# Row fetches by SyncE beside GpSimd's gathers, and a loop of sixteen batches in a graph-convolution kernel

**Profile.** How to read it: one execution, slowest core, us unless ns; L and a number is a source line. 1 busy time by engine, 2 the same in 40 slices (tenths; PEclk the granted TensorE clock), 3 DMA queues, 4 the chain that set the end, 5 groups by cost and what they waited for, 6 DMA issues and landing times.

```text
span 3472.6 us, 97071 instructions
## 1 busy us (share of the span) xinstructions
PE 3175.6 (91%) x24279; PEld 1959.2 (56%) x24279; DVE 3217.5 (93%) x8262; ACT 2712.0 (78%) x9783; POOL 2599.1 (75%) x2741
## 2 busy tenths in 40 slices
PE   5999999999999999999999999999999999999997
PEld 3665555555555555555555555555555555555554
DVE  7999999999999999999999999999999999999997
ACT  5888877777777777777777777777777777777776
POOL 7777777777777777777777777777777777777774
PEclk9999999999999999999999999999999999999998
DMA  4112111111111111111111111111111111111121
GB/s 115 35 34 38 34 35 34 34 34 34 34 33 32 34 34 34 34 34 34 34 34 34 34 34 34 34 34 34 34 34 34 34 32 33 34 34 34 34 34 40
DMA packets 205705, 126.54 MB, mean 36 GB/s; under 512 B 107664, under 2 KB 180181, under 8 KB 205269
## 3 DMA queue, kind: packets, MB, share of 16 engines
q0 software_dynamic: 87584, 45.02, 10.8%
q1 hardware_dynamic: 118100, 81.30, 8.8%
HBM read 124.49 MB, written 1.60 MB: 36 GB/s over the span
## 4 chain that ended last, share of the span: by engine, by line
PE 26%; DVE 23%; POOL 18%; issue 16%; DMA 13%; DVEq 2%; POOLq 1%; ACT 1%; SPq 0%; ACTq 0%
POOL rows L410 18%; DMA rows<-x_rows_dram,src_slot 11%; PE pick_ps L473 10%; PE w_ps L443 6%; DVE prod L804 5%; PE win_ps L456 5%; DVE prod L794 5%; DVE win_sum L895 3%; PE w_ps L437 2%; DVE prod_s L782 2%; DVE sum_s L811 2%; PE hid_ps L428 2%; DVE inputs L789 1%; DMA src_slot<-src_dram 1%; DVE masks L841 1%
## 5 line engine op out<-in xcount | busy, mean ns | idle before, releaser
L410 POOL DMA_INDIRECT rows<-x_rows_dram,src_slot x2737 | 2598.9, 950 | 839.9 <-issue 731.9
L589 ACT ACTIVATE inputs<-rows,sh_slot 128x32 f32<-128x32 f32 x3125 | 747.6, 310 | 700.1 <-DMA rows<-x_rows_dram,src_slot 630.9
L473 PE MATMUL pick_ps<-x_high,masks 128*128 128x384 f32 (+1 forms) x3104 | 1143.9, 369 | 0.0
L473 PE MATMUL pick_ps<-x_low,masks 128*128 128x384 f32 (+1 forms) x3104 | 1057.6, 341 | 0.0
L456 PE MATMUL win_ps<-prod,onehot 128*32 128x360 f32 x6250 | 636.7, 477 | 226.5 <-issue 145.9
L443 PE MATMUL w_ps<-w_sb,hidden 64*128 64x256 f32 x6250 | 808.0, 378 | 0.3 <-ACT hidden L577 0.3
L473 PEld LDWEIGHTS pick_ps<-x_high,masks 128*128 128x128 f32 x3104 | 582.7, 188 | 281.3 <-issue 278.8
L794 DVE TENSOR_TENSOR prod<-w_ps,inputs 128x768 f32<-128x768 f32 (+1 forms) x782 | 739.4, 945 | 0.0
L597 ACT ACTIVATE dist<-cst,dst_sb 128x32 f32<-128x32 f32 x3125 | 737.3, 308 | 0.4 <-issue 0.4
L443 PEld LDWEIGHTS w_ps<-w_sb,hidden 64*128 64x128 f32 x6250 | 605.2, 190 | 61.9 <-ACT hidden L577 0.8
L473 PEld LDWEIGHTS pick_ps<-x_low,masks 128*128 128x128 f32 x3104 | 585.0, 188 | 2.2
(11 more groups left out here) (71 smaller groups left out, 2216.2 us busy)
## 6 DMA issues: line engine op xcount, KB each, us to landing
feat_slot<-feat_dram SPq DMA_DIRECT2D x196, 256.0 KB
rows<-x_rows_dram,src_slot POOLq DMA_INDIRECT x2737
node_slot<-pick_keys_dram SPq DMA_DIRECT2D x195, 64.0 KB
sh_slot<-sh_dram SPq DMA_DIRECT2D x196, 32.0 KB
src_slot<-src_dram SPq DMA_DIRECT2D x196, 8.0 KB
y_sb<-x_table_dram SPq DMA_DIRECT2D x1, 1664.0 KB, 10.8
dst_sb<-dst_dram SPq DMA_DIRECT2D x1, 1568.0 KB, 6.9
first_sb<-dst_first_dram SPq DMA_DIRECT2D x1, 1568.0 KB, 10.4
```

The costliest lines, as they stand in the source:

```text
L410: pool.indirect_dma_start(out=rows[:, u, t, :], out_offset=None, in_=x_rows, in_offset=bass.IndirectOffsetOnAxis(ap=src_slot[u // LOAD][:, ...
L473: mm = pe.matmul(pick_ps[:, 0:some * ROW], masks[s][:, low, :], table[:, low, 0:some, :].rearrange("p h c -> p (h c)"), start=low == 0 and ...
L589: op = act.activation(inputs[:, u % 2, t, 0:ROW], rows[:, u, t, :], ACT.Copy, scale=sh_slot[u // LOAD][:, u % LOAD, t, 0:1])
```

**Timings so far.**

| | before |
|---|---|
| median of three runs, us | 3473.88 (3472.42 to 3474.99) |
| the profiled execution, us | 3474.55 |
| its span, us | 3472.6 |
| TensorE matmul busy, us | 3175.6 (91%) |
| VectorE busy, us | 3217.5 (93%) |
| ScalarE busy, us | 2712.0 (78%) |
| GpSimd busy, us | 2599.1 (75%) |
| granted TensorE clock over the span | 0.995 |
| moved by DMA | 126.54 MB, 36 GB/s |

**Reference program.**

```python
h = relu(edge_feat @ W1 + b1)                      # 400000 x 64
w = (h @ W2 + b2).reshape(e, 4, 8, 8)
s = node_attr[:, :8]
v = node_attr[:, 8:].reshape(n, 8, 3)
s_e, v_e = s[src], v[src]                          # the gather by source node
m0 = ALPHA * (einsum('ei,eio->eo', s_e * sh0, w_000) + C110 * einsum('eim,em,eio->eo', v_e, sh1, w_110))
m1 = ALPHA * (einsum('ei,em,eio->eom', s_e, sh1, w_011) + einsum('eim,eio->eom', v_e * sh0, w_101))
out0 = segment_sum(m0, dst) + SI_SCALE * (s @ si_w0)
out1 = segment_sum(m1, dst) + SI_SCALE * einsum('nim,io->nom', v, si_w1)
x = layernorm(x + concatenate([out0, out1]))
```

**Change tried.** The loop does sixteen batches a step, so `rows` has sixteen places, half-step loads cover eight batches, and the keys of the picks come four pairs at a time. In batch 8 of each step but the first, the fourth tile is no longer gathered by GpSimd: SyncE reads its 128 source indices from DRAM into registers, sixteen at a time, and issues 128 DMAs of one row each, 80 of them in the second half of the step before and 48 in the first half of the step. That is 48 tiles in all. ScalarE and VectorE wait for four more semaphores in that batch. SyncE's loads of source indices wait for `scaled` instead of for the gathers. In the setup, the first destinations of the windows are loaded once for two batches, the destinations in four parts, and the loads and the check of the destinations stand in another order.

```diff
-UNROLL = 8
+UNROLL = 16
 LOAD = UNROLL // 2
...
+SYNC_U = 8
+EARLY = 80
+LOT = 16
...
-        first_sb = sb("first_sb", [P, padded * TILES], I32)
+        first_sb = sb("first_sb", [P, padded // 2, TILES], I32)
...
+        fetched = [sem(f"fetched{q}") for q in range(TILES)]
...
+        def is_fetched(i, u):
+
+            return u == SYNC_U and (not isinstance(i, int) or i > 0)
+
         def landed(i, u, n):
 
+            if u == SYNC_U:
+                return 48 * i + 64
...
-            return tiles(u, last) - is_picked(i, u, last)
+            return tiles(u, last) - is_picked(i, u, last) - is_fetched(i, u)
...
+            def fetch(i, some):
+
+                for at in range(some.start, some.stop, LOT):
+                    sp.load(node_regs, sync_src[0:1, bass.ds(i * P + at, LOT)])
+                    if at == 0:
+                        sp.wait_ge(prods_done, UNROLL * (i - 1) + SYNC_U + 1)
+                    for k in range(LOT):
+                        node = sp.snap(node_regs[k], min_val=0, max_val=n_nodes - 1)
+                        sp.dma_start(rows[at + k:at + k + 1, SYNC_U, PICK_T, :],
+                                     x_rows[bass.ds(node, 1), :]).then_inc(fetched[(at + k) // NEAR], 16)
+
+            node_regs = [sp.alloc_register(f"node{k}") for k in range(LOT)]
 
             def step(i, first, more):
                 free_edges(UNROLL * i)
@@
                 sp.wait_ge(keys_found, PAIRS * i + 1)
-                load_nodes_of(PAIRS * i + 4, 1)
-                for u in (3, 1, 0, 2):
-                    sp.wait_ge(gathered[u], landed(i, u, TILES))
+                load_nodes_of(PAIRS * i + PAIRS // 2 + 2, 1)
+                if not first:
+                    fetch(i, range(EARLY, P))
+
+                sp.wait_ge(scaled, UNROLL * i + LOAD)
                 load_src(2 * i + 2, 0)
                 free_edges(UNROLL * i + LOAD)
                 load_edges(2 * i + 2, 0)
-                sp.wait_ge(keys_found, PAIRS * i + 3)
-                load_nodes_of(PAIRS * i + 6, 0)
+                sp.wait_ge(keys_found, PAIRS * i + PAIRS // 2 + 1)
+                load_nodes_of(PAIRS * i + PAIRS + 2, 0)
                 if more or tail > LOAD:
-                    for u in (7, 5, 6, 4):
-                        sp.wait_ge(gathered[u], landed(i, u, TILES))
+                    fetch(i + 1, range(EARLY))
+                    sp.wait_ge(scaled, UNROLL * (i + 1))
                     load_src(2 * i + 3, 1)
...
             if tail > LOAD:
+                fetch(n_iters - 1, range(EARLY, P))
                 free_edges(UNROLL * (n_iters - 1))
...
+                if is_fetched(i, u):
+                    for q in range(TILES):
+                        act.wait_ge(fetched[q], 16 * NEAR * i)
...
+                        if is_fetched(i, v):
+                            for q in range(TILES):
+                                dve.wait_ge(fetched[q], 16 * NEAR * i)
...
+    sync_src = src.reshape(batches, TILES * P)[SYNC_U::UNROLL, PICK_T * P:]
```

More of the change, by code:

```diff
@@ L91, in at_least, with build @@
         eng.wait_ge(sem, value)
-def build(nc, x_rows, x_cols, x_table, src, pick_keys, pick_src, dst, dst_first, first_cols, dst_rows, feat,
+def build(nc, x_rows, x_cols, x_table, src, sync_src, pick_keys, pick_src, dst, dst_first, first_cols, dst_rows, feat,
           sh, w1, b1,
@@ L99, in build @@
     padded = 2 * first_cols.shape[1]
+    n_groups = padded // 2 * TILES
     n_iters = -(-n_batches // UNROLL)
@@ L106, in build @@
     n_steps = quarter // NODE_STEP
-    assert n_iters >= 4 and n_steps >= 4 and tail == 6 and 2 <= last_tiles < 2 * TILES
+    assert n_iters >= 4 and n_steps >= 4 and tail % 2 == 0 and tail > LOAD and 2 <= last_tiles < 2 * TILES
     assert nodes_pad == QUARTERS * n_steps * NODE_STEP >= n_nodes + WINDOW
@@ L111, in build @@
     picks = n_pairs - 1 - FREE
-    assert UNROLL == 8 and pick_src.shape[1] == picks and picks == PAIRS * (n_iters - 1)
+    assert pick_src.shape[1] == picks and 3 <= tail // 2 - 2 < 3 + PAIRS // 2
     assert pick_keys.shape[1] == (PAIRS * n_iters + 1) * P
@@ L164, in build @@
         first_nodes = sb("first_nodes", [P, P], I16)
-        node_slot = [sb(f"node_slot{s}", [P, 2, P], I16) for s in range(2)]
+        node_slot = [sb(f"node_slot{s}", [P, PAIRS // 2, P], I16) for s in range(2)]
         key_row = [sb(f"key_row{s}", [P, P], I16) for s in range(2)]
@@ L199, in build @@
         consts_in = sem("consts_in")
-        dst_in = sem("dst_in")
+        dst_in = [sem(f"dst_in{k}") for k in range(CHECKS)]
+        first_in = sem("first_in")
         src_in = [sem(f"src_in{s}") for s in range(2)]
@@ L277, in tiles, with picks_in_pair @@
             return (last_tiles + 1 - u % 2) // 2 if is_last_pair(u, last) else TILES
+        def picks_in_pair(w, last):
+            return not last or w <= tail // 2 - 2
         def is_picked(i, u, last):
             return u % 2 == 1 and (not isinstance(i, int) or i > 0 or u // 2 >= FREE) and not is_last_pair(u, last)
+        def is_fetched(i, u):
+            return u == SYNC_U and (not isinstance(i, int) or i > 0)
         def landed(i, u, n):
+            if u == SYNC_U:
+                return 48 * i + 64
             if u % 2 == 0:
@@ L319, in _ @@
             load_src(0, 0)
[L320 to L325, removed]
+            for to, what in ((cst[:, :], consts), (self_w[:, :], self_in_w), (w1_sb[:, :], w1),
                              (b1_sb[:, :], b1), (w2_sb[:, :], w2), (b2_sb[:, :], b2)):
                 sp.dma_start(to, what).then_inc(consts_in, 16)
+            sp.dma_start(first_sb[:, :, :].rearrange("p q t -> p (q t)"), dst_first.broadcast_to([P, n_groups])
+                         ).then_inc(first_in, 16)
+            sp.dma_start(lane_first[:, :], first_cols).then_inc(first_in, 16)
+            for k in range(CHECKS):
+                part = slice(k * 2 * n_groups // CHECKS, (k + 1) * 2 * n_groups // CHECKS)
+                sp.dma_start(dst_sb[:, part], dst[:, part]).then_inc(dst_in[k], 16)
             load_edges(0, 0)
+            load_src(1, 1)
             sp.dma_start(x_rest, x_table).then_inc(table_in, 16)
-            for to, what in ((lane_key[:, :], lane_keys), (high_const[:, :], high_consts), (pick_nodes[:, :], pick_src)):
+            for to, what in ((lane_key[:, :], lane_keys), (high_const[:, :], high_consts),
+                             (pick_nodes[:, :], pick_src)):
                 sp.dma_start(to, what).then_inc(picks_in, 16)
@@ L337, in load_nodes_of @@
                 sp.dma_start(node_slot[s][:, :, :].rearrange("p k e -> p (k e)"),
-                             pick_keys[:, bass.ds((k - 1) * P, 2 * P)].broadcast_to([P, 2 * P])
+                             pick_keys[:, bass.ds((k - 1) * P, PAIRS // 2 * P)].broadcast_to([P, PAIRS // 2 * P])
                              ).then_inc(nodes_in[s], 16)
@@ L480, in pick_part @@
                 r, w = PAIRS * i + u // 2, u // 2
-                if u % 2 == 0 and (not first or w > 0) and (not last or w == 0):
+                if u % 2 == 0 and (not first or w > 0) and picks_in_pair(w + 1, last):
                     pick(r, w % 2, range(SOME_LOWS, LOWS))
-                if u % 2 == 1 and not last:
+                if u % 2 == 1 and picks_in_pair(w + 2, last):
                     pick(r + 1, (w + 1) % 2, range(0, SOME_LOWS))
@@ L525, in _ @@
             pe.wait_ge(zeroed, 4)
+            hidden_pair(0, 0)
             pe.wait_ge(bias_split, 7)
-            hidden_pair(0, 0)
             edge_weights(0, 0)
@@ L639, in step @@
                             one_hot(i, u)
-                        if not last and u % 2 == 0:
+                        if u % 2 == 0 and picks_in_pair(u // 2 + 2, last):
                             key_distances(PAIRS * i + u // 2 + 1, (u // 2 + 1) % 2)
-                        if not last and u % 2 == 1:
+                        if u % 2 == 1 and picks_in_pair(u // 2 + 2, last):
                             distant_masks(PAIRS * i + u // 2 + 1, (u // 2 + 1) % 2)
@@ L698, in _ @@
             dve.memset(acc[:, 0:nodes_pad // 2], 0.0).then_inc(acc_zeroed, 1)
-            dve.wait_ge(dst_in, 48)
             dve.wait_ge(consts_in, 16 * 6)
[L703 to L721, removed]
             def piece(k):
@@ L740, in _ @@
                                      op0=ALU.mult, op1=ALU.add).then_inc(bias_split, 1)
[L742 to L745, removed]
+            dve.wait_ge(first_in, 32)
+            dve.scalar_tensor_tensor(out=neg_place, in0=first_sb[:, :, 0], scalar=cst[:, C_LANE:C_LANE + 1],
+                                     in1=lane_first[:, :], op0=ALU.add, op1=ALU.subtract).then_inc(checked, 1)
+            pairs_each = padded // 2 // CHECKS
+            for k in range(CHECKS):
+                at, w = k * pairs_each, 2 * TILES * pairs_each
+                dve.wait_ge(dst_in[k], 16)
+                local, dst_of = (a[:, k * w:(k + 1) * w].rearrange("p (q b t) -> p b q t", b=2, t=TILES)
```

(34 more changed lines are left out.)

**Outcome.** Slower: a run takes 25.6% more time than it did.

The kernel became slower by a quarter: 4359.78 us (4357.79 to 4368.26) against 3474.12 us for the kernel before, a ratio of 1.2558 with a 95% interval of 1.2543 to 1.2572. The 886 us, spread over the 48 steps that fetch rows, are 18.5 us a step.

A forecast was written before the change was run, and what follows sets the result against it. GpSimd's gathers were taken to bound the kernel before and after. From 3474 us, 60 us for 48 fewer gathers and 3 us for the row buffers came off, giving 3411 us, with a range of 3396 to 3540.

The forecast's parts named there:

- the price of a register load: In SyncE's queue, eight register loads a step that no row prices, at an assumed 1 us each, 8 us in all.
- GpSimd's gathers bound the kernel before: Through the whole edge loop: 2737 gathers, one every 1.2516 us, 3426 us, with only about 48 us outside them.
- one less of 56 is worth 60 us: In GpSimd's queue, one gather of 56 fewer per sixteen batches, 48 x 1.2516 = 60 us, all on the path.
- the other engines have the room to follow: VectorE did 2.51 instructions per us early against 2.40 later, 4.7% in hand; the pace needed rises 1.8%.
- a row costs SyncE 0.37 to 0.48 us: In SyncE's queue, 128 single-row loads a step, priced by the spacing of consecutive issues: 47 to 61 us.
- The other terms of SyncE's step: Besides rows and register loads: some six other transfers, 3 us, and waiting for one batch before the buffer is free, 4 us.
- SyncE's step nearly fills GpSimd's: SyncE's row loads, register loads, other transfers and buffer wait nearly fill the step of 16 x 4.30 = 69 us.
- the likeliest case: Whole kernel: GpSimd stays the bound and the time falls to 3411 us; chance of faster 0.68.
- The forecast's own case for a slower kernel: SyncE becomes the bound at 61 + 8 + 3 + 4 = 76 us a step, about 3750 us; chance of slower 0.26.
- the reordered setup: In the setup before the edge loop, the new order of loads and check was given no gain.
- the doubled row buffers: Twice as many row buffers remove GpSimd's short wait near 45 us, worth 2 to 3 us.

**Why the prediction was wrong.**

The main cause of the loss: SyncE's queue, not GpSimd's gathers, became the bound. SyncE's serial work is 88.9 us a step of sixteen batches (2012.19 to 2101.10 us), and inside the loop it waits for nobody, while GpSimd's gathers need 55 x 1.25 = 68.8 us. Of the 88.9 us, about 54 are 128 single-row DMAs and about 25 are eight register loads. With the register loads taken out of the loop and every row DMA kept, the kernel took 3415.4 us; with the loads kept and one DMA in place of sixteen, 3413.0 us; with both, 4359.8 us. Neither half of the fetch is the bound by itself; their sum is, as they stand one behind the other in one queue.

The step of the prediction that failed is the price of a register load: 1 us was assumed, with no row behind it, and 3.1 us were measured, so the eight of a step took 25 us where 8 were put. With that, the forecast's assumption that SyncE's work fits beside the gathers fell.

Point by point:

- That GpSimd's gathers bound the kernel before, and that one less of 56 is worth 60 us: right. With the register loads and one row DMA in place of sixteen behind each, the kernel was 59.5 us faster than before (3412.99 against 3472.52), with the gathers at their pace of 800 in 1000 us. The forecast of 3411 us is what the change gives where SyncE has time.
- That the other engines have the room to follow: right as far as used. VectorE's pace rose by 2.0% in that run.
- That a row costs SyncE 0.37 to 0.48 us: the size was right, 0.42 us in the loop, 54 us a step, and in part by luck. The range was read off the spacing of large loads, which take 0.33 to 0.43 us to issue; a row takes 0.23 us, and the other 0.19 us are register instructions and gaps.
- That a register load costs 1 us: this is the step that failed. The 3.1 us of each hold a pointer read of 1.1 us, a read of 1.73 us for sixteen registers, and some 0.25 us around them.
- The other terms of SyncE's step were smaller misses: the jump back of its loop, 2.5 us a step, was not in the sum; the other transfers were eight and not six, about 5 us for the 3 put; and the 4 us put for waiting did not come.
- That SyncE's step nearly fills GpSimd's: it was said, and yet the likeliest case was priced as if it fitted. With a row at the middle of its range the forecast's own sum was 54 + 8 + 3 + 4 = 69 us, no less than GpSimd's 69, before the register load had any measured price. The forecast's own case for a slower kernel had the right mechanism but gave 76 us a step and 3750 us; 88.9 us a step give 3411 + 48 x 20 = about 4370 us, and 4360 was measured.
- That the reordered setup gives nothing and the doubled row buffers 2 to 3 us: not contradicted. With the fetch alone taken out, the kernel took 3470.9 us, 0.9995 of the time before (0.9986 to 1.0005); GpSimd's wait of 2.7 us near 45 us, which the buffers were to remove, is gone there, but a gain of that size can't be told from zero.

The Trainium skill, "Runtime: NRT & Kernel Launch", section "Instruction fetch mechanics", puts a register load from device memory at about 200 ns a register; 128 registers a step would be an estimate of 26 us by it. The trace has 105 ns for each register more, and 1.1 us besides for the pointer of each load; the measurement decides, and that both come near 25 us a step at sixteen registers a load is chance.

**What to carry to other kernels.**

Before handing work from a bound engine to one that looks idle, add up the serial time of every instruction that the idle engine must do in a step, register loads and loop jump included, and compare it with the step; what has no price in the trace must be given a wide one, not a round one. Where that sum comes out near the step, the likeliest case is not the gain. And an in-order queue that also carries other loads delays those too: here GpSimd waited 16 to 20 us in each step for source indices whose load stood behind 80 row DMAs.

**What the runs showed of the hardware.**

- A register load of a dynamic part of a tensor in device memory came as two loads in SyncE's queue, each of which stops it: 1.1 us for the pointer, then 0.89 us for eight or 1.73 us for sixteen registers. With one row DMA in place of sixteen behind each load, the pointer took 0.83 us; why it is longer beside more DMAs is not shown. Twice as many loads for the same registers added 556 us to the kernel, in one run.
- The jump back of SyncE's loop, with 128 row DMAs in its body, stopped its queue for 2.5 us. The chain in order of time, in the kernel after:

```profile
2065.20 0.06 SPq L410
2065.34 2.52 issue
2067.99 0.07 SPq L333
```

- The trace shows nothing that was waited for there. The Trainium skill, "Runtime: NRT & Kernel Launch", section "Instruction fetch mechanics", says that a taken branch to code outside what is buffered must fetch it first. The instruction queue of the profile agrees in kind: 14 packets in the kernel before, 250 with the loop of sixteen and no fetch, 251 with one row DMA for sixteen, and 529 in the kernel after. Which engine's code they carry, and that the stop was for them, is not shown.
- The granted TensorE clock fell during the wait for the rows. Two stretches of the kernel after (length, TensorE, weight loads, VectorE, ScalarE and GpSimd busy, clock, DMA share, GB/s):

```profile
2084.00:2101.00 17.00, 0.00 (x0) 0.00 (x0) 0.15 (x1) 0.00 (x0) 13.04 (x14) 0.61 0.09 14
2101.00:2106.00 5.00, 3.02 (x16) 1.52 (x18) 3.33 (x8) 4.32 (x17) 2.08 (x3) 0.50 0.57 157
```

- In 17 us without a matmul the clock averaged 0.61, and the matmuls after them ran at 0.50, the lower of its two levels, 1.2 GHz. From 2088 to 2108 us it was 0.50; 20 us at half speed in a step of 88.9 make a mean of 0.89, and 0.885 was measured. TensorE's 93 us more of busy time (3268.3 against 3175.6) go the same way. The low clock is a result of the wait and not a cause of the loss, since SyncE waits for no matmul in the loop.
